# Attention inside a mixture-of-experts loop: two key blocks a visit, four score banks, a three-bank product ring

## What was changed

A visit handles two key blocks: four score matmuls into four banks, one exp of 128x2048, four value matmuls. A job has 4 visits in place of 8. The X buffer has four blocks in place of two. In a chunk with two jobs, GpSimd adds the exps of the first and VectorE those of the second. Values go to one bank, which ScalarE copies to SBUF. The four score banks and the value bank leave three banks for the product ring, and the products' order is new. Denominators of the jobs of a chunk are computed in the next chunk's first stage, after groups 3 and 7, and VectorE does the reciprocal. The key/value pair of a job is loaded a chunk earlier. Layer norm goes in single pairs of tiles over twelve places instead of six double ones, with the loads ahead. The second half of the convolution has a buffer of its own and is spread over slots. Output tiles are finished in the order in which they are done: 6 inside a pass's last chunk instead of 4, 13 in the last pass, and results are stored from buffers apart from the loads.

```diff
-SLOT1 = [1, 4, 7, 10, 13, 16, 19, 22]
-SLOT2 = [1, 2, 4, 5, 7, 8, 10, 11, 13, 14, 16, 17, 20, 22, 23, 25]
-DEN0 = 19
+VISIT = {0: {}, 1: {1: 0, 7: 1, 13: 2, 19: 3},
+         2: {1: 0, 4: 1, 7: 2, 10: 3, 13: 4, 16: 5, 19: 6, 22: 7}}
+LAST = 25
+DENI = [3, 7]
+BANKS = [[(P2, 0), (P1, 0), (P6, 0), (P5, 0), (P3, 0), (P1, 3), (P6, 3), (P5, 3), (P3, 3), (P2, 3)],
+         [(P2, 1), (P1, 1), (P6, 1), (P5, 1), (P3, 1), (P7, 0), (P4, 0), (P7, 1), (P4, 1)],
+         [(P2, 2), (P1, 2), (P6, 2), (P5, 2), (P3, 2), (P7, 2), (P4, 2), (P7, 3), (P4, 3)]]
+ORDER = [BANKS[s % 3][s // 3] for s in range(28)]
+OSLOT = [{5: 0, 9: 1, 13: 2, 17: 3, 21: 4, 25: 5},
+         {4: 0, 6: 1, 8: 2, 12: 3, 14: 4, 16: 5, 18: 6, 20: 7, 22: 8, 23: 9, 25: 10, 26: 11, 27: 12}]
-LNB = {1: 8, 2: 12, 17: 16, 18: 20, 33: 24, 34: 28}
+LN1 = {1: {0: 10}, 2: {0: 14}, 17: {0: 16}, 18: {0: 18}, 19: {0: 20}, 20: {0: 22},
+       33: {0: 24, 1: 26}, 34: {0: 30}}
+LN2 = {0: 8, 1: 12, 33: 28}
+LNI = [7, 13]
...
-        pS = ps("pS", [128, 1024], F32)
-        pV0 = ps("pV0", [128, 512], F32)
-        pV1 = ps("pV1", [128, 512], F32)
-        pF = [ps(f"pF{i}", [128, 512], F32) for i in range(4)]
+        pS = ps("pS", [128, 2048], F32)
+        pV = ps("pV", [128, 512], F32)
+        pF = [ps(f"pF{i}", [128, 512], F32) for i in range(3)]
...
             def ring_free(r):
-                if r >= 4:
-                    kind, v = RUSER[r - 4]
+                if r >= 3:
+                    kind, v = RUSER[r - 3]
...
+                    for j in range(pend):          # first stage, TensorE
+                        if i == DENI[j]:
+                            denominators(JB[gc] - pend + j, j)
...
+                    for k in range(2):             # scores(v)
+                        kc = 2 * (v % 4) + k
+                        ks = slice(kc * 128, (kc + 1) * 128)
+                        e.matmul(M[2 * k], kp[g % 2][0:64, ks],
+                                 q[0:64, n % 2, :], start=True, stop=True)
+                        mm = e.matmul(M[2 * k + 1], kp[g % 2][64:128, ks],
+                                      q[64:128, n % 2, :], start=True, stop=True)
+                    mm.then_inc(s_sc, 1)
...
                     if s == 0:
-                        e.wait_ge(s_h, 16 * gc + group_no(gc, 3, 0) + 1)
-                    if s == 2:
                         e.wait_ge(s_h, 16 * gc + group_no(gc, 7, 0) + 1)
...
-                def inverse(n):
-                    e.wait_ge(s_den, n + 1)
-                    e.activation(out=RB, in_=pS[:, 0:512], func=AF.Ln).then_inc(s_rb, 1)
-                    e.wait_ge(s_rb, 2 * n + 1)
-                    e.activation(out=RB, in_=RB, func=AF.Exp, scale=-1.0).then_inc(s_rb, 1)
+                def value_out(n):
+                    e.wait_ge(s_av, 4 * (n + 1))
+                    if n >= 2:
+                        e.wait_ge(s_ao, n - 1)
+                    e.wait_ge(s_fc, 16 * (n // 16))
+                    e.activation(out=Vs[:, n % 2, :], in_=pV[:, :], func=AF.Identity).then_inc(s_ve, 1)
...
                     if m >= 2:
-                        e.wait_ge(s_sum, 7 * n2 + max(kc2, 1))
+                        e.wait_ge(s_sum[SIDE[n2]], added(n2, v2))
-                    e.activation(out=X[:, k % 2, :], in_=pS[:, :], func=AF.Exp,
-                                 scale=SCALE_ATT).then_inc(s_ex, 1)
+                    e.activation(out=Xf[:, 2048 * (m % 2):2048 * (m % 2) + 2048], in_=pS[:, :],
+                                 func=AF.Exp, scale=SCALE_ATT).then_inc(s_ex, 1)
...
+            def job_out(n, j):
+                e.wait_ge(s_den, n + 1)
+                e.reciprocal(out=RB[j], in_=M[j]).then_inc(s_rc, 1)
+                e.wait_ge(s_rc, n + 1)
+                e.wait_ge(s_ve, n + 1)
+                e.tensor_tensor(out=ao[:, pr, qt * 512:(qt + 1) * 512], in0=Vs[:, n % 2, :], in1=RB[j],
                                 op=ALU.mult).then_inc(s_ao, 1)
...
+            def add_exps(n, v, k):                 # VectorE, second job of two
+                e.wait_ge(s_ex, m + 1)
+                ...
+                    e.tensor_tensor(out=acc[:, 1, :], in0=acc[:, 1, :], in1=X[:, s + k, :],
+                                    op=ALU.add).then_inc(s_sum[1], 1)
```

More of the change, by code:

```diff
@@ L38, in job_table @@
     for p in range(NPASS):
-        cs = job_chunks(p)
-        for c in cs:
+        for c in range(0 if p % 2 else 4, 15):
             per[p * NCHK + c] = 1
-        for c in cs[:16 - len(cs)]:
+        for c in ([8] if p % 2 else range(4, 9)):
             per[p * NCHK + c] = 2
@@ L61, with tile_of @@
 DEST = {P1: (0, 0), P2: (0, 0), P6: (1, 0), P7: (1, 1), P5: (1, 1), P4: (1, 0), P3: (0, 1)}
[L62 to L69, removed]
+FREED = {prod: 1 + max(s for s in range(28) if ORDER[s][0] == prod) for prod in range(7)}
+USED = {min(s for s in range(28) if ORDER[s][0] == prod): prod for prod in range(7)}
+def tile_of(s):
+    prod, t = ORDER[s]
+    mh, dh = DEST[prod]
+    return dh, t + 4 * mh
+OPEN_Y = {min(s for s in range(28) if tile_of(s) == (dh, t)) for dh in range(2) for t in range(8)}
+DONE_Y = sorted((1 + max(s for s in range(28) if tile_of(s) == (dh, t)), dh, t)
+                for dh in range(2) for t in range(8))
+FO = [(dh, t) for _, dh, t in DONE_Y]
+YD = [n for n, _, _ in DONE_Y]
+OSLOT = [{5: 0, 9: 1, 13: 2, 17: 3, 21: 4, 25: 5},
+         {4: 0, 6: 1, 8: 2, 12: 3, 14: 4, 16: 5, 18: 6, 20: 7, 22: 8, 23: 9, 25: 10, 26: 11, 27: 12}]
+FSLOT = [{s + 2: k for s, k in OSLOT[i].items() if s + 2 < 28} for i in range(2)]
+assert FO[3][0] == 1 and FO[2][0] == 0
 def group(gc, i):
@@ L95 @@
 RG, RQ, RP, RUSER = ring_table()
-LNB = {1: 8, 2: 12, 17: 16, 18: 20, 33: 24, 34: 28}
-XT_NEED = [8, 16, 24, 32]
-CONV0 = {0: (0, 3), 1: (3, 6)}
+LN1 = {1: {0: 10}, 2: {0: 14}, 17: {0: 16}, 18: {0: 18}, 19: {0: 20}, 20: {0: 22},
+       33: {0: 24, 1: 26}, 34: {0: 30}}
+LN2 = {0: 8, 1: 12, 33: 28}
+LNI = [7, 13]
+XLOAD = {(0, "top"): 8, (0, 12): 10, (1, "top"): 12, (1, 12): 14, (16, 4): 16, (17, 1): 18,
+         (18, 1): 20, (19, 1): 22, (32, 4): 24, (33, "top"): 26, (33, 1): 28, (33, 12): 30}
+XT_NEED = [8, 16, 24, 32]
+XN_DONE = [8 + 2 * sum(1 for g in LN1 for i in LN1[g] if g <= gc)
+           + 2 * sum(1 for g in LN2 if g < gc) for gc in range(NGC)]
+CONV1 = {0: (0, 3), 1: (3, 6), 2: (6, 8), 33: (1, 3), 34: (4, 8)}
+CONV2 = {32: {12: (0, 0)}, 33: {20: (0, 3)}}
+for g_ in (2, 34):
+    CONV2[g_] = {s_: (1, n_) for n_, s_ in enumerate((2, 6, 10, 14, 18))}
 def build_program():
@@ L195, in build_program @@
[L195 to L198, removed]
+        kwb = [X[:, i, :].rearrange("p (a b) -> p a b", b=128) for i in range(4)]
+        vbb = kvb[:, 1024:2048].rearrange("p (a b) -> p a b", b=128)
+        cacc = [qw.bitcast(F32).rearrange("p a b -> p (a b)"), q.bitcast(F32).rearrange("p a b -> p (a b)")]
+        XF = X.bitcast(F32)
+        RB = [XF[:, 0, :], XF[:, 2, :]]
@@ L199, in build_program @@
+        res = [acc[:, i // 2, (i % 2) * 512:(i % 2) * 512 + 512] for i in range(4)]
+        Xf = X.rearrange("p a b -> p (a b)")
+        Vb = Vs.bitcast(BF16)
+        hl = [X[:, 2 * j:2 * j + 2, :] for j in range(2)]
         rstdi, vvi = rstd.bitcast(I32), vv.bitcast(I32)
@@ L274, in build_program, with norm @@
         block = es.enter_context(nc.Block())
+        def norm(T):
+            return X[:, 2 + T % 2, :] if 16 <= T < 24 else Vb[:, T % 2, :]
         def kvno(b, kt, i):
@@ L314, in x_load @@
                 if T % 8 < 2 and T >= 16:
-                    for s in range(4):
-                        e.wait_ge(s_st[s], 16 * 4 * (T // 8 - 1))
+                    e.wait_ge(s_fc, 16 * (T // 8 - 1))
+                if T == 8:
+                    e.wait_ge(s_l1, 2)
                 e.dma_start(out=xtw[T % 2],
@@ L360, in _ @@
                 p, c = gc // NCHK, gc % NCHK
[L361 to L367, removed]
+                half = p % 2
+                last = p == NPASS - 1
+                if (gc, "top") in XLOAD:
+                    x_load(XLOAD[gc, "top"])
+                    x_load(XLOAD[gc, "top"] + 1)
                 if c == 0 and p > 0:
-                    for k in range(4, 16):
-                        final((p - 1) * 16 + k)
+                    for k in range(6, 16):
+                        store((p - 1) * 16 + k)
                         if k < 12:
                             xr_load((p - 1) * 16 + k + 4)
-                for n in range(JB[gc], JB[gc + 1]):
-                    if n % 2 == 0:
-                        pair_load(n // 2)
                 if p == 0:
@@ L392, in _ @@
                                 t_load(gc + 1, prod)
[L393 to L400, removed]
+                if not early:
+                    next_pairs(gc)
+            for k in range(len(FSLOT[1]), 16):
+                store((NPASS - 1) * 16 + k)
                 if k < 12:
@@ L603, in _, with denominators @@
                 nj = NJOB[gc]
-                pend = gc > 0 and NJOB[gc - 1] > 0
```

(110 more changed lines are left out.)

442 lines of the change are left out of this document (217 added, 225 removed).

## The program it belongs to

```python
def _L0_attn_ref(x, ...):                      # 16 heads of 64
    q = x @ q_w.T + q_b                        # 2048 queries a sequence
    xd = depthwise_conv(x, conv_w, stride 2) + conv_b
    k = xd @ k_w.T + k_b                       # 1024 keys a sequence
    v = xd @ v_w.T + v_b
    att = softmax(einsum('bhnd,bhmd->bhnm', q, k) / 8)
    return einsum('bhnm,bhmd->bhnd', att, v) ... @ out_w.T + out_b

def _L0_ffn_ref(x, ...):                       # 8 experts, all of them computed
    norm_g = gate of the best expert, close to 1
    h = gelu(einsum('nd,edh->neh', xf, w1) + b1)
    y = einsum('neh,ehd->ned', h, w2) + b2
    return (y * norm_g[:, None, None]).sum(axis=1)

xn = layernorm(x)
return x + attn(xn) * silu(ffn(xn))            # x: 16 x 2048 x 1024
```

## Baseline

| | before |
|---|---|
| time, median of 3 | 4554.77 us (4552.44 to 4556.7) |
| profiled execution, its own time / span shown | 4564.18 us / 4562.6 us |
| PE busy | 4192.8 us, 92% |
| DVE / ACT / POOL busy | 2138.7 / 1592.5 / 1432.2 us |
| mean granted clock of TensorE | 0.974 |
| clock in 2300:2400, 2400:2500 us (PE busy 73.40 and 74.67 us) | 0.88, 0.86 |
| clock in 2200:2300, 2500:2600 us (PE busy 100.00 us each) | 1.00, 1.00 |
| other PE waits: score matmul for the load of keys; group L730 for DVE's add; group L620 for gelu | 26.2 us in 2; 21.8 us in 15; 9.9 us in 1 |
| exp of 128x1024 (L842, ACT) | 1024 ns each, x512 |
| add of exps 128x1024 (L454, POOL) | 2127 ns each, x384 |
| float32 operation of 128x1024 on DVE (L986) | 1225 ns each, x64 |
| 4500:4563 us, the end | PE busy 41.00 us, DVE busy 43.30 us |

### One profiled run, no edit

One profiled execution on the slowest core, in us unless ns is written; L12 is line 12 of the kernel. 1 busy time (PEld: TensorE's weight loads), 2 busy tenths in 40 slices (PEclk: granted clock), 3 DMA queues, 4 the chain that ended last, 5 costly groups with the idle time before them and its releaser, 6 DMA issues.

```text
span 4562.6 us, 64204 instructions; the slowest of 8 cores (4535.5 to 4562.6 us)
## 1 busy us (share of the span) xinstructions
PE 4192.8 (92%) x19730; PEld 1757.6 (39%) x19730; DVE 2138.7 (47%) x3388; ACT 1592.5 (35%) x2001; POOL 1432.2 (31%) x1395
## 2 busy tenths in 40 slices
PE   6899889999978999999977998899999899999998
PEld 3343333443423444444433433334434344444443
DVE  5654444555544444445554533334454444444445
ACT  2213444333333333333322134343333333333332
POOL 1213443333033333333201134433330433333330
PEclk9999999999989999999988999999999999999999
DMA  7875355666735455555656653445456445555443
GB/s 147 156 121 115 69 89 92 118 111 107 156 82 108 86 96 109 106 103 99 122 138 123 119 104 65 98 74 109 100 114 139 84 93 109 109 102 102 92 101 106
DMA packets 207186, 487.22 MB, mean 107 GB/s; under 512 B 39176, under 2 KB 43400, under 8 KB 205328
## 3 DMA queue, kind: packets, MB, share of 16 engines
q0 software_dynamic: 114944, 272.75, 40.1%
q1 hardware_dynamic: 91920, 210.38, 14.5%
HBM read 697.01 MB, written 58.72 MB: 166 GB/s over the span
## 4 chain that ended last, share of the span: by engine, by line
PE 79%; DMA 8%; ACT 4%; issue 3%; DVE 3%; POOL 2%; SPq 1%; DVEq 0%; ACTq 0%; POOLq 0%
PE pF L620 34%; PE pF L730 31%; DMA out<-xt 4%; PE pV L694 4%; PE pS L679 4%; DMA xt<-x 3%; ACT X L842 2%; PE pF L653 2%; ACT L818 1%; POOL acc L450 1%; PE pS L705 1%; PE pS L564 1%; ACT hl L818 1%; PE pS L570 1%; PE pV L570 1%
## 5 line engine op out<-in xcount | busy, mean ns | idle before, releaser
L620 PE MATMUL pF<-xn,W 128*128 128x512 bf16 x8192 | 1813.5, 381 | 9.9 <-ACT h L796 9.9
L1084 DVE TENSOR_TENSOR y<-pF,y 128x512 f32<-128x512 f32 x1728 | 1182.5, 690 | 934.7 <-PE pF L730 820.2
L796 ACT ACTIVATE h<-pF,b1s 128x512 bf16<-128x512 f32 x1024 | 697.1, 687 | 1318.0 <-PE pF L620 1315.8
L620 PEld LDWEIGHTS pF<-xn,W 128*128 128x128 bf16 x8192 | 785.6, 98 | 953.5 <-issue 34.7
L730 PE MATMUL pF<-W,h 128*128 128x512 bf16 x4096 | 1000.8, 381 | 4.1 <-DVE y L1084 3.7
L454 POOL TENSOR_TENSOR acc<-acc,X 128x1024 f32<-128x1024 f32 x384 | 816.9, 2127 | 337.1 <-ACT X L842 326.9
L842 ACT ACTIVATE X<-pS 128x1024 bf16<-128x1024 f32 x512 | 524.3, 1024 | 956.3 <-PE pS L681 408.9
L730 PE MATMUL pF<-W,hs 128*128 128x512 bf16 x3072 | 771.8, 388 | 18.1 <-DVE y L1084 18.1
L409 POOL DMA_DIRECT2D W<-w x512 | 276.3, 540 | 1511.2 <-PE pF L620 1468.1
L1008 DVE TENSOR_TENSOR hs<-h 128x512 bf16<-128x512 bf16 (+1 forms) x192 | 98.6, 514 | 1023.5 <-ACT h L796 1023.5
L730 PEld LDWEIGHTS pF<-W,h 128*128 128x128 bf16 x4096 | 370.8, 98 | 504.3 <-issue 112.7
(11 more groups left out here) (123 smaller groups left out, 2103.1 us busy)
## 6 DMA issues: line engine op xcount, KB each, us to landing
W<-w POOLq DMA_DIRECT2D x512, 256.0 KB, 4.4
W<-w POOLq DMA_DIRECT2D x208, 512.0 KB, 6.9
W<-w2s SPq DMA_DIRECT2D x192, 512.0 KB, 6.3
w2s<-W SPq DMA_DIRECT2D x64, 512.0 KB, 7.8
xt<-x SPq DMA_DIRECT2D x64, 256.0 KB, 4.0
out<-xt SPq DMA_DIRECT2D x64, 256.0 KB, 3.9
xt<-x SPq DMA_DIRECT2D x24, 512.0 KB, 10.2
qws<-qw POOLq DMA_DIRECT2D x32, 256.0 KB, 4.4
```

What stands on the lines that cost most here:

```text
L620: mm = e.matmul(F[r % 4], W1[:, u, cc, :], xn[half][:, cc, ts * 512:(ts + 1) * 512], start=(cc == 0), stop=(cc == 7))
L796: e.activation(out=h[:, u, ts * 512:(ts + 1) * 512], in_=F[RG[gc, i] % 4], func=AF.Gelu, bias=b1[:, uh * 8 + u, e_i:e_i + 1]).then_inc(s_h, 1)
L1084: e.tensor_tensor(out=yt, in0=F[RP[gc, s] % 4], in1=b2bc[:, dh, :] if c == 0 and prod in FIRST else yt, op=ALU.add).then_inc(s_y, 1)
```

## Expected

TensorE was taken to bound the kernel, 4193 of 4563 us busy. From 4555 us, less 279 of waits, 65 of changes of kind and 45 of clock, plus 34 of new costs, came 4200 us, range 4125 to 4310.

## On the chip

The kernel now needs 9.1% less time.

| | before | after |
|---|---|---|
| time, median of 4 runs each | 4554.03 us | 4139.42 us |
| ratio, 95% interval | | 0.9088 (0.907 to 0.9106) |
| profiled execution, its own time / span shown | 4564.18 / 4562.6 us | 4140.12 / 4138.5 us |
| PE busy | 4192.8 us, 92% | 4044.6 us, 98% |
| PE idle (span less busy) | 369.8 us | 93.9 us |

The kernel became 415 us faster. One of its four executions took 4913.9 us, with the cores of one die at a mean clock of 0.82; the ratio leaves it out. Between the profiled executions the difference is 424 us, as that of the kernel before lay 10 us above its median: PE idles 276 us less and is busy 148 us less.

What follows compares the result with a forecast made beforehand.

Steps and rivals of the forecast that it cites:

- Idle time: TensorE's waits for layer norm, exp, inverse and keys, and the kernel's end: 279 us together to be saved.
- Exp: Value matmuls' wait for the exp in two-job chunks: visits three groups apart, about 2.6 us, save 90 of 102 us.
- inverse: Scores' wait for the Ln/Exp inverse: moving it to a first stage with VectorE little used saves 68 of 71 us.
- keys: TensorE's wait for the load of keys: all 26 us go.
- layer norm: Transposes' wait for the layer norm's tile: tiles loaded ahead and transposes after group 7 save 85 of 105 us.
- the end: The end of the kernel becomes shorter, saving about 10 us.
- Changes of kind: TensorE's switches between value and score pairs: 256 double visits each save 0.09 us twice and one entry, some 65 us.
- The clock: TensorE's granted clock, lower in stretches with long waits: mean 0.974 costs about 119 us, of which 45 come back.
- VectorE falling behind in the second half of a two-job chunk: VectorE's adds overfill the visit spacing and the ring has one bank less: 2 us lost in each of 12 chunks.
- New waits elsewhere: Waits that the change adds outside the two-job chunks: 10 us charged.
- The strongest way to the other side: Three-bank ring: 1792 second-stage groups each wait some 0.25 us for VectorE's add, 448 us, giving about 4615; slower 0.03.

## Afterwards

### Why the prediction was right in its sum, and where a step failed

The forecast was 4200 us with 4125 to 4310 as the range, and 4139 was measured. The main cause of the gain is that TensorE, which bounds the kernel, no longer waits: 276 of the 424 us between the profiled executions are idle time that went (370 to 94 us). The rest is 148 us less busy time for the same 19730 matmuls. Of that, 57 us are an estimate of what the granted clock no longer took, and 51 us are fewer changes between value and score matmuls within a visit, by a run that put them back. About 23 us are fewer entries into visits (256 times 0.09 us, from the timelines only), and 17 us are not assigned.

- **Idle time, 279 us forecast in five terms, 270 measured for them.** Exp 90 forecast, 87 measured; inverse 68 and 71; keys 26 and 26; layer norm 85 and 79; the end, from the last matmul on, 10 and 6. Taking each wait row, asking what the new order leaves of it, and adding up worked. That 279 is so near the 276 by which all idle time fell is chance: in the 276 about 22 us of waits that the forecast did not name are gone as well, and some 17 us of new ones are in it.
- **The reason for the exp's wait was half wrong.** The forecast put all of it down to visits standing too close. With only a second accumulator in the old kernel the wait fell from 101.9 to 61.3 us and the kernel by 1.51% (ratio 0.9849, interval 0.981 to 0.9889). So 41 us were a handover: once in each of 12 chunks the second job's first add waited for VectorE's split of the first job's sums. The forecast had the row that says so, a longest wait of 4.7 us where the mean was 1.2, and did not follow it back. The remaining 47 us (61.3 to 14.5) fit the wider spacing and larger buffer, which were not tried apart.
- **The inverse.** Forecast as a move to a stage with idle engines. Moving it alone in the old kernel, still on ScalarE, took its wait from 71.3 to 5.9 us and the kernel to 0.9861 of its time, 63 us less; 12 us came back as waits for the exp.
- **The layer norm.** The forecast gave tiles loaded ahead and later transposes as one reason. Loading the tiles of four chunks at the chunk's top again put back 53 us of waits and 8 us of half clock, in a profiled execution of 4198 us. But those waits stood at the denominators, behind VectorE's statistics; the transposes waited 30.8 us, as with early loads (32.5). So the new order needs the loads ahead; what share of the 79 us they brought, and what share the later transposes, was not tried apart.
- **Changes of kind, 65 us forecast, about 74 found.** Putting value, score, value, score back into every visit took the ratio from 0.9088 to 0.9201, and TensorE's busy time up by 51 us; the entries are the other 23. The forecast's own terms, 0.09 us twice and 0.1 us once in each of 256 visits, make 72 us and not 65. It saved two changes in all 256 visits, where 204 have both kinds, and priced a change at 0.09 us, where it is nearly 0.12 (a visit of 1.32 us against 1.09, with two changes more); the two errors offset each other.
- **The clock, 45 us forecast, 57 found, from a wrong stake.** The forecast read the mean clock of 0.974 as a cost of 119 us. Summed over the half-speed stretches TensorE was busy for only 128 of 242 us, so no more than 64 us was ever at stake. The Trainium skill ("TensorE: Matmul & The Clock Gate", Terms) puts the penalty at about the throttled time times the share of pulses left out; an estimate by that is 121 us here. The trace gives 64, as the engine was idle for nearly half of that time, and the measurement decides.
- **The step that failed: VectorE falling behind in the second half of a two-job chunk, charged at 2 us in each of the 12 chunks.** VectorE does run almost without a break there, as forecast (timeline below), but none of TensorE's 19 waits for its add lies in a two-job chunk. With all adds of exps given to GpSimd the kernel took the same time (ratio 0.9075 against 0.9088), with the same 19 waits (17.6 us against 17.7), so VectorE's adds had cost nothing. What was overlooked, as far as the timelines tell: the ring holds two more groups of 0.87 us and a visit adds 1.1 us, and a lag of VectorE within that is absorbed. These 24 us were charged and not paid.
- **New waits elsewhere, 10 us forecast, about 16 found.** Waits for a bank of the ring sum up to 17.7 us in 19. With four banks they were 7.1 us in 14, beside one of 14.7 us at the change of a pass, which made the row look larger before (21.8 us) than after. The first wait for a gelu is 4 us longer (14.1 against 9.9), and the denominators wait 0.8 us. Whether the missing bank or the new order of the products makes the ring's 11 us was not tried.

The forecast gain was 355 us, that between the profiled executions 424. The 69 us between them are 31 of idle time, 12 of the clock, 9 of the changes of kind and the 17 that are not assigned. The 31 are the 24 not paid and the 22 of waits not named (14.7 at the change of a pass, the others under 3 each), less 9 that the five terms fell short and about 6 of new waits above the 10.

VectorE in a two-job chunk of the changed kernel (start us, us, operation):

```profile
386.97 1.21 DVE L1070 TENSOR_TENSOR acc<-acc,X 128x1024 f32<-128x1024 f32 x1
388.11 1.28 DVE L1183 TENSOR_TENSOR y<-pF,y 128x512 f32<-128x512 f32 x2
389.30 1.21 DVE L1070 TENSOR_TENSOR acc<-acc,X 128x1024 f32<-128x1024 f32 x1
```

The strongest way to the other side, each of 1792 groups waiting 0.25 us for a bank of the shorter ring, did not come about: there were 19 such waits, of 17.7 us together and not 448.

### What to carry to other kernels

When one engine is over 90% busy, list its waits and follow the longest instance of each row back through every engine, not only the mean: here one handover of a single accumulator hid inside a row that looked like latency, and a second buffer alone brought 69 us (51 to 87 by the interval). The same look keeps one from praising a row that fell for another reason, as the ring's did here. Work that has slack of a whole stage (here an inverse and a sum of exps) can go to the stage or engine with idle time: the early inverse stopped holding TensorE up on ScalarE too, and the sum took the same time on GpSimd as shared with VectorE. Price a low clock by the busy time inside the half-speed stretches, not by the mean.

### What the hardware showed that was not expected

- A half-speed stretch lies mostly on the wait itself: with x tiles loaded late, four waits of 13.3 us each had some 13.7 us of 1.2 GHz with only 4 to 5 us of matmuls in it, 2 us lost a wait. Shorter stretches with TensorE mostly busy came in the two-job chunks of the kernel before: of 655.10:662.00 it was busy for 5.45 us, nearly all of it after a 4.7 us wait for the exp had ended, and 2.7 us were lost.
- The clock can stay lower in a busy stretch. In the run with more changes of kind within a visit, cores 0 and 1 ended 26 us after core 3. Core 1 in a stretch of it, and below core 3 of the same execution (length, busy us and count of PE, PEld, DVE, ACT and POOL, granted clock, DMA share, GB/s):

```profile
2208.80:2369.50 160.70, 157.67 (x623) 65.61 (x622) 88.02 (x158) 30.02 (x42) 22.89 (x58) 0.81 0.66 123
```

```profile
2208.80:2369.50 160.70, 155.28 (x741) 70.61 (x740) 98.00 (x175) 36.21 (x51) 25.80 (x63) 1.00 0.76 140
```

  Core 1 issued 623 matmuls in the time of core 3's 741 at a clock of 0.81, with TensorE busy 98% and 97% of the time. No wait of the kernel explains it. Core 1 of the old kernel with a second accumulator had 146 us at 0.81 near its start (140.6 of them busy, about 26 us lost), and with the inverse moved 162 us, all busy (about 30 us lost).
- A DVE reciprocal of 128x512 took 3.36 us, 4.9 times an add, and with one of them in its first stage a one-job chunk of the changed kernel left TensorE no idle time (busy 59.10 of 59.10 us).
